# Scores of a gated attention cell made by half-array matmuls, two heads each, with the per-engine orders planned anew

**Trace summary.** The page is one execution under the profiler, slowest core; times in us unless marked ns, Lnnn a source line. Parts: engine busy times, 40 slices in busy tenths (PEclk is TensorE's granted clock), DMA queues, the critical chain, the costliest instruction groups (busy, mean ns, idle before and its releaser), DMA issues.

```text
span 108.7 us, 2159 instructions; the slowest of 8 cores (107.4 to 108.7 us)
## 1 busy us (share of the span) xinstructions
PE 96.9 (89%) x703; PEld 72.3 (67%) x703; DVE 91.3 (84%) x258; ACT 90.4 (83%) x165; POOL 50.6 (47%) x95
## 2 busy tenths in 40 slices
PE   0999899999999999999999998778897599989790
PEld 0999789774757768575895382256566488968680
DVE  0655832999999999999999999999999999999751
ACT  0860889879998999998989598999999999997740
POOL 7934180000008698854778362638127927660000
PEclk9999999999999999999999999999999999999999
DMA  1989999300000000000000000000000000002124
GB/s 8 222 192 309 349 294 246 4 1 6 2 3 3 11 0 0 0 3 0 0 6 0 0 3 0 0 0 0 0 6 0 0 0 0 6 0 100 66 83 146
DMA packets 7187, 5.62 MB, mean 52 GB/s; under 512 B 2680, under 2 KB 6904, under 8 KB 7176
## 3 DMA queue, kind: packets, MB, share of 16 engines
q1 hardware_dynamic: 7072, 5.43, 17.6%
q10 hardware_dynamic: 104, 0.05, 0.5%
HBM read 4.39 MB, written 1.05 MB: 50 GB/s over the span
## 4 chain that ended last, share of the span: by engine, by line
PE 58%; DVE 34%; issue 2%; ACT 2%; POOL 2%; POOLq 0%; DVEq 0%; ACTq 0%
PE score L488 11%; PE bank L502 11%; DVE hid L1421 10%; PE bank L359 7%; DVE hid L1428 7%; DVE mx L1436 6%; PE bank L411 4%; PE bank L590 3%; PE hidden L411 3%; PE bank L397 2%; PE bank L573 2%; PE bank L459 2%; PE bank L438 2%; PE hidden L590 2%; PE bank L478 2%
## 5 line engine op out<-in xcount | busy, mean ns | idle before, releaser
L502 PEld LDWEIGHTS bank<-vals,cmat 128*128 128x128 f32 x128 | 15.4, 192 | 1.6 <-issue 0.5
L488 PE MATMUL score<-q_heads,qk 128*128 128x512 f32 x32 | 16.5, 606 | 0.0
L1097 POOL TENSOR_SCALAR ve<-mv 128x1 f32<-128x1 f32 (+2 forms) x14 | 3.2, 227 | 26.7 <-DVE mv L1351 17.5
L502 PE MATMUL bank<-vals,cmat 128*128 128x33 f32 x128 | 15.2, 273 | 0.0
L536 PE MATMUL hidden<-xt,w1t 128*128 128x256 f16 (+1 forms) x64 | 11.3, 312 | 0.9 <-DVE hid L1428 0.5
L882 ACT ACTIVATE hid<-hidden,conv_bias,tap 128x256 f32<-128x256 f32 (+1 forms) x16 | 10.2, 660 | 1.9 <-PE hidden L536 1.8
L803 ACT ACTIVATE q_heads<-qk 32x512 f32<-32x512 f32 (+1 forms) x20 | 10.8, 539 | 0.2
L1307 DVE SCALAR_TENSOR_TENSOR cmat<-score,decay 128x512 f32<-128x512 f32 x16 | 10.8, 674 | 0.0
L908 ACT ACTIVATE hq<-bank 128x512 f16<-128x512 f16 x16 | 9.2, 611 | 1.7 <-PE bank L573 1.5
L1098 POOL TENSOR_TENSOR rs<-ve,half_neg 128x1 f32<-128x1 f32 (+2 forms) x14 | 9.7, 695 | 1.2
L359 PE MATMUL bank<-ident_f 128*128 128x128 f32 x38 | 7.5, 388 | 2.9 <-POOL ident_h L1073 2.9
(11 more groups left out here) (155 smaller groups left out, 254.9 us busy)
## 6 DMA issues: line engine op xcount, KB each, us to landing
x_in<-in_x SPq DMA_DIRECT2D x2, 512.0 KB, 7.6
ctx_rows<-in_ctx SPq DMA_DIRECT2D x2, 512.0 KB, 9.2
hid<-in_w SPq DMA_DIRECT2D x1, 1024.0 KB, 12.8
hid<-in_w SPq DMA_DIRECT2D x2, 512.0 KB, 11.2
out<-mid SPq DMA_DIRECT2D x2, 256.0 KB, 2.5
out<-mid SPq DMA_DIRECT2D x4, 128.0 KB, 1.9
keys<-parts SPq DMA_DIRECT2D x18, 2.0 KB
ln_row<-in_ln_scale SPq DMA_DIRECT2D x1, 128.0 KB, 9.1
```

The source lines that it names most:

```text
L488: pe.matmul(b_score[:, c, :], qk[:, i, KC + c, :], q_heads[:, i % RING, c].rearrange("p r s -> p (r s)"), start=True, stop=True).then_inc( ...
L502: mm = pe.matmul(b_cell[:, CELL * h:CELL * (h + 1)], cmat[:, i % 2, h // HALF, h % HALF, :], vals[:, i, h, :], start=True, stop=True)
```

**Timings so far.**

| what | value |
|---|---|
| median of 3 runs | 110.7 us |
| span of the profiled execution, slowest core | 108.7 us |
| spans of the 8 cores | 107.4 to 108.7 us |
| granted TensorE clock, mean of each core | 0.998 to 1.000 |
| PE, DVE, ACT, POOL busy | 96.9, 91.3, 90.4, 50.6 us |
| shares of the chain that ended last | PE 58%, DVE 34%, issue 2%, ACT 2%, POOL 2% |

**Computes.**

```python
# the cell, for one sequence; q = layernorm(x), k = v = ctx_1024
ifg = concatenate([q, k, v], -1)
ig = (ifg @ igate_w.T + igate_b).T
fg = (ifg @ fgate_w.T + fgate_b).T
log_f = log_sigmoid(fg)
cs = cumsum(log_f, axis=1)
log_D = where(tril, cs[:, :, None] - cs[:, None, :], -inf) + ig[:, None, :]
max_log_D = max(log_D, axis=-1, keepdims=True)
D_mat = exp(log_D - max_log_D)
qk = einsum('hsd,htd->hst', qh, kh) / sqrt(DH)
C = qk * D_mat
normalizer = maximum(abs(C.sum(-1, keepdims=True)), exp(-max_log_D))
h = einsum('hst,htd->hsd', C / (normalizer + EPS), vh)      # heads joined, then layernorm * ln_scale
x = x + h
# the feed-forward part
z = bit_linear(layernorm(x), w1)                             # 256 -> 1024
z = silu(depthwise_conv1d(z, conv_w, conv_b))                # 3 taps along the sequence
x = x + bit_linear(z, w2)                                    # 1024 -> 256
```

**Modification.**

- `score(i)` makes all eight heads of a sequence by four matmuls. Each uses 64 of the 128 partitions (one half of the array's rows) and 256 columns, two heads; `a` is the half of the partitions and the PSUM bank, `c` the chunk of 128 channels and the half of the bank. One semaphore step follows all four, and `score(i)` waits until both halves of the sequence before are weighed.
- The heads in a bank are now (0, 1, 4, 5) and (2, 3, 6, 7); `exponents`, `values`, `rows` and `head_neg` follow that order through `of_half`, `HEAD_AT` and `head_at`.
- `q_pad` replaces the ring `q_heads` and holds all eight sequences. It is written by two instructions over all 128 partitions for one or two sequences, scaled by `of_slot`, a column of ones and zeros by partition. The clearing of `q_heads` by ScalarE and GpSimd is gone.
- VectorE makes `head_at` and `of_slot` at the start.
- The order of calls is new on all four engines, over the whole kernel.

```diff
@@ -84,6 +84,7 @@
         ident_h = sb("ident_h", [P, P], F16)
         row_of = sb("row_of", [P, GROWS], BF16)
         head_of = sb("head_of", [P, HEADS], BF16)
+        head_at = sb("head_at", [P, HEADS], BF16)
         head_neg = sb("head_neg", [P, HEADS], BF16)
         seq_of = sb("seq_of", [P, SEQS], BF16)
         ones_f = sb("ones_f", [P, P], F32)
@@ -111,7 +112,8 @@
         rs1 = sb("rs1", [P, B], F32)
         xn = sb("xn", [P, B, D], F32)
         qk = sb("qk", [P, B, 2 * KC, S], F32)
-        q_heads = sb("q_heads", [P, RING, KC, HALF, S], F32)
+        q_pad = sb("q_pad", [P, B, KC, 2, S], F32)
+        of_slot = sb("of_slot", [P, 2], F32)
         zmin = sb("zmin", [GROWS, GROUPS, S], F32)
         softp = sb("softp", [GROWS, GROUPS, S], F32)
         csum = sb("csum", [GROWS, GROUPS, S], F32)
@@ -199,7 +201,6 @@
         tap_ready = sem("tap_ready")
         w_rounded = [sem("w1_rounded"), sem("w2_rounded")]
         w_cut = [sem("w1_cut"), sem("w2_cut")]
-        zeroed = sem("zeroed")
         keys_filled = sem("keys_filled")
         rows_filled = sem("rows_filled")
@@ -285,6 +286,12 @@
         SCALE_OF = {n: k for k, seqs in enumerate(SCALED) for n in seqs}
         MAXIMA = [(k, half) for seqs in FFN for half in range(2) for k in range(len(SCALED)) if SCALED[k][0] in seqs]
 
+        HEAD_AT = (0, 1, 4, 5, 2, 3, 6, 7)
+
+        def of_half(ap, a):
+
+            return ap.rearrange("p (c a r) -> p a c r", c=KC, a=2)[:, a]
+
         def tokens(q):
 
             at = FFN[q][0] % SEQS * S
@@ -447,9 +454,7 @@
 
             def exponents(i, c):
 
-
                 g = i // SEQS
-                heads = slice(HALF * c, HALF * (c + 1))
                 if i == 0 and c == 0:
                     pe.wait_ge(masks, 1)
                 if i == 0:
@@ -460,10 +465,9 @@
                 if i < UNPACKED:
                     if i == 0 and c == 0:
                         pe.wait_ge(parts_ready, 1)
-                    at = HEADS * i + HALF * c
                     pe.matmul(dec_bank[c], parts[:, g, 0, :],
-                              row_of[0:STACK, at:at + HALF].unsqueeze(2).broadcast_to([STACK, HALF, S]),
-                              start=False, stop=False)
+                              of_half(row_of[0:STACK, HEADS * i:HEADS * (i + 1)], c).unsqueeze(3).broadcast_to(
+                                  [STACK, KC, 2, S]), start=False, stop=False)
                     depth = STACK
                 else:
                     if c == 0:
@@ -475,18 +479,24 @@
                     pe.wait_ge(rows_filled, 1)
                 if i % SEQS == 0:
                     pe.wait_ge(spread, 2 * g + c + 1)
-                pe.matmul(dec_bank[c], keys[0:depth, i, :], rows[0:depth, g, heads, :].rearrange("p j s -> p (j s)"),
+                pe.matmul(dec_bank[c], keys[0:depth, i, :],
+                          rows[0:depth, g, HALF * c:HALF * (c + 1), :].rearrange("p j s -> p (j s)"),
                           start=False, stop=True).then_inc(exponent, 1)
 
-            def score(i, c):
+            def score(i):
 
                 pe.wait_ge(q_ready, i + 1)
                 if i == 0:
-                    pe.wait_ge(qk_ready, c + 1)
-                if i:
-                    pe.wait_ge(cmat_ready, 2 * (i - 1) + c + 1)
-                pe.matmul(b_score[:, c, :], qk[:, i, KC + c, :], q_heads[:, i % RING, c].rearrange("p r s -> p (r s)"),
-                          start=True, stop=True).then_inc(scores, 1)
+                    pe.wait_ge(qk_ready, UNIT.index((True, 0)) + 1)
+                    pe.wait_ge(qk_ready, 2)
+                else:
+                    pe.wait_ge(cmat_ready, 2 * i)
+                for c in range(KC):
+                    for a in range(2):
+                        half = slice(a * P // 2, (a + 1) * P // 2)
+                        mm = pe.matmul(b_score[:, a, 2 * c * S:2 * (c + 1) * S], qk[half, i, KC + c, :],
+                                       q_pad[half, i, c].rearrange("p r s -> p (r s)"), start=True, stop=True)
+                mm.then_inc(scores, 1)
 
             def values(i):
 
@@ -496,10 +506,10 @@
                     pe.wait_ge(vals_ready, i // SEQS + 1)
                 if i:
                     pe.wait_ge(cell_step, 4 * i)
-                for h in range(HEADS):
-                    if h % HALF == 0:
-                        pe.wait_ge(cmat_ready, 2 * i + h // HALF + 1)
-                    mm = pe.matmul(b_cell[:, CELL * h:CELL * (h + 1)], cmat[:, i % 2, h // HALF, h % HALF, :],
+                for at, h in enumerate(HEAD_AT):
+                    if at % HALF == 0:
+                        pe.wait_ge(cmat_ready, 2 * i + at // HALF + 1)
+                    mm = pe.matmul(b_cell[:, CELL * h:CELL * (h + 1)], cmat[:, i % 2, at // HALF, at % HALF, :],
                                    vals[:, i, h, :], start=True, stop=True)
                 mm.then_inc(cell_psum, 1)
...
@@ -595,145 +605,137 @@
             turn_gate_weights()
             turn_qk(0)
             turn_qk(1)
+            turn_qk(2)
             gate(0)
-            gate(1)
-            turn_qk(2)
             turn_qk(3)
             turn_qk(4)
+            turn_qk(5)
+            gate(1)
             gate(2)
             gate(3)
+            turn_qk(6)
+            turn_qk(7)
             gate(4)
-            turn_qk(5)
-            turn_qk(6)
-            score(0, 0)
-            turn_qk(7)
             gate(5)
             gate(6)
             gate(7)
             exponents(0, 0)
+            score(0)
             exponents(0, 1)
-            score(0, 1)
             exponents(1, 0)
+            turn_floor(0)
             exponents(1, 1)
-            score(1, 0)
-            turn_floor(0)
+            exponents(2, 0)
+            score(1)
             values(0)
-            score(1, 1)
-            score(2, 0)
-            exponents(2, 0)
+            total_weights()
+            exponents(2, 1)
+            score(2)
+            exponents(3, 0)
             values(1)
-            exponents(2, 1)
-            exponents(3, 0)
-            score(2, 1)
-            total_weights()
-            score(3, 0)
             exponents(3, 1)
+            score(3)
+            exponents(4, 0)
             values(2)
-            score(3, 1)
-            score(4, 0)
+            exponents(4, 1)
+            score(4)
+            turn_weights(0, 0)
             values(3)
+            exponents(5, 0)
             turn_floor(1)
...
@@ -769,13 +771,6 @@
                 act.activation(qk[:, pair, half, :], qk_bank[u][:].rearrange("p (k c s) -> p k c s", k=2, c=KC),
                                ACT.Copy).then_inc(qk_ready, 1)
 
-            def clear_heads():
-
-                act.wait_ge(idents, 1)
-                act.activation(q_heads[:, 0:RING // 2].rearrange("p k c r s -> p (k c r s)"),
-                               half_neg[:, 0:1].broadcast_to([P, RING // 2 * KC * HALF * S]), ACT.Copy,
-                               scale=0.0).then_inc(zeroed, 1)
-
             def fill_keys():
 
                 act.wait_ge(selectors, 1)
@@ -787,20 +782,17 @@
 
                 act.wait_ge(selectors, 1)
                 act.activation(rows[STACK:DEEP],
-                               head_of[STACK:DEEP].unsqueeze(1).unsqueeze(3).broadcast_to([PARTS * HEADS, GROUPS, HEADS, S]),
+                               head_at[STACK:DEEP].unsqueeze(1).unsqueeze(3).broadcast_to([PARTS * HEADS, GROUPS, HEADS, S]),
                                ACT.Copy).then_inc(rows_filled, 1)
 
             def spread_heads(i, n):
 
                 act.wait_ge(qk_ready, UNIT.index((False, i // 2)) + 1)
                 if i == 0:
-                    act.wait_ge(zeroed, 2)
-                if i >= RING:
-                    act.wait_ge(scores, 2 * (i + n - 1 - RING) + 2)
-                at = i % RING
-                for r in range(HALF):
-                    rows = slice(DH * r, DH * (r + 1))
-                    ins = act.activation(q_heads[rows, at:at + n, :, r, :], qk[rows, i:i + n, 0:KC, :], ACT.Copy)
+                    act.wait_ge(selectors, 1)
+                for r in range(2):
+                    ins = act.activation(q_pad[:, i:i + n, :, r, :], qk[:, i:i + n, 0:KC, :], ACT.Copy,
+                                         scale=of_slot[:, r:r + 1])
                 ins.then_inc(q_ready, n)
 
             def log_sigmoid(g):
@@ -915,140 +907,139 @@
 
             load_gates()
             act.preload_act_table_set("natural_log_exp_and_others")
-            clear_heads()
-            fill_keys()
+            fill_rows()
             place_gate_weights()
             copy_qk(0)
             copy_qk(1)
-            fill_rows()
             copy_qk(2)
             copy_qk(3)
             copy_qk(4)
+            fill_keys()
+            copy_qk(5)
             spread_heads(0, 1)
             log_sigmoid(0)
-            copy_qk(5)
             copy_qk(6)
+            spread_heads(1, 1)
             copy_qk(7)
-            spread_heads(1, 1)
```

(236 more changed lines are left out.)

199 lines of the change are left out of this document (89 added, 110 removed).

**Predicted.** TensorE and VectorE both bound the score stage, only TensorE is lightened; the first weighing 1.0 to 1.3 us earlier, VectorE's tenths and a tail of 0.5 either way sum to about 1.4 us less: 109.3 us, range 107.6 to 110.9.

**After the run.** Change in run time: +2.2%.

The changed kernel takes 113.5 us (median of 4 runs, 113.3 to 113.6) against 110.8 us before: a ratio of 1.0216 with a 95% interval of 1.0172 to 1.026. It is 2.2% slower, where 109.3 us was predicted; the quotient of the two medians is 1.025. The ratios in this document leave out executions in a slower state, in which the cores of one die fall behind at a lower clock or the time is over 1.5% above the kernel's fastest.

The account below looks back on a forecast made before the run.

Parts of the forecast that it names:

- almost all that TensorE saves in the score stage becomes idle time, at no cost: Score stage, 20 to 60 us: nearly all TensorE and ScalarE save becomes their idle time; VectorE gives back at most some tenths.
- The scores of a sequence: Score matmuls: if two half-array matmuls run side by side, a sequence costs 0.85 to 1.1 us instead of 1.72.
- the first weighing comes 1.0 to 1.3 us earlier: Front: earlier gate activation (0.5 us), norms inside VectorE's wait (0.35) and one score less bring the first weighing, at 25.18, forward.
- VectorE's work is the same, so little is gained behind the first weighing: Score stage: VectorE's arithmetic is unchanged and it stays nearly full, so it carries the earlier start to the end.
- some tenths: Score stage, 20 to 60 us: the most, in us, that VectorE was to give back.
- a tail of up to 0.5 either way: End of the kernel: the new order of the tail may add or lose 0.5 us.
- The strongest rival named: Score stage: one hand-over per sequence adds 0.3 to 0.4 us VectorE wait in seven sequences, 2.5 us; about 112.0; slower 0.13.

**Why the prediction was wrong.**

**The main cause.** The change let TensorE's clock fall to its lower level in two places, and it put work on x ahead of work that did not need x. In the middle, between the last scores and the first feed-forward matmuls, TensorE had so much less to do that the clock was at half for 6.8 us on every core. In front, before the first weighing (VectorE's product of scores and decays), TensorE and ScalarE waited for the normalised x on the cores where x lands late, and the clock fell there too. Both were shown by mending them: with eleven matmuls that compute nothing put into the middle and the first calls in their old order, the changed kernel goes from 1.0216 to 0.9884 of the time before, at full clock on all cores. The matmuls in the middle alone are worth 1.8 points, the old first calls alone 1.1.

**The step that failed: almost all that TensorE saves in the score stage becomes idle time, at no cost.** The time was saved, but it was not free; the prediction had no term for the clock. The scores of a sequence went from 1.72 to 1.06 us as forecast, and the last weighing came 31.6 to 31.9 us after the first instead of 35.2. Then the clock fell from 2.4 to 1.2 GHz on every core, somewhere between 55 and 69 us. On core 1 it fell at 57 us. In 50 to 57 us TensorE had been busy 6.24 of 7 us, against 7.00 on the same core of the kernel before, and no pause was over 0.59 us. The two rows, changed kernel first (PE, PEld, DVE, ACT, POOL, granted clock, DMA share, GB/s):

```profile
50.00:57.00 7.00, 6.24 (x61) 4.99 (x58) 6.63 (x24) 5.41 (x12) 6.39 (x13) 1.00 0.01 2
50.00:57.00 7.00, 7.00 (x65) 5.88 (x64) 6.90 (x27) 6.27 (x14) 5.05 (x10) 1.00 0.01 2
```

On five of the eight cores the half clock met the first matmuls of the feed-forward part, as these lines of TensorE's timeline show (changed kernel, core 3):

```profile
63.49 3.62 PE L546 MATMUL hidden<-xt,w1t 128*128 128x512 f16 x8
```

and the same eight in the kernel before, core 4:

```profile
60.51 1.89 PE L536 MATMUL hidden<-xt,w1t 128*128 128x512 f16 x8
```

On the other three it was nearly or wholly over by then and had slowed the work ahead of them; their first feed-forward matmul started 6.3 us after the last weighing, against 5.0 us on the five. VectorE, which should have been full, stood idle 3.0 us between 50 and 70 us. From the first weighing to the last output the cores needed 81.3 to 82.3 us instead of 80.9; with the eleven matmuls 79.8 to 80.1. That is 1.2 to 2.5 us lost to the clock.

That saving score time is by itself enough to lose the clock was shown on the old kernel: with half of the score columns left out and nothing else changed, it fell to half for 6.8 or 10.2 us between 36.8 and 48.7 us, and the kernel took 112.8 to 113.3 us instead of 110.8. The Trainium skill, "TensorE: Matmul & The Clock Gate", Part 1, says that activity is what releases the throttle and that this clock gate has the two levels 1.2 and 2.4 GHz. The traces here agree on both: a stretch made lighter lost the upper level, and eight matmuls of 512 columns took 3.62 us in the lower state and 1.89 in the upper. The prediction had no rival that named the clock, although the old profile showed it at 1.00 with TensorE full, and although the old kernel already streams matmuls that compute nothing at several places (the calls `keep_warm`, `stream` and `stream_decay`), none of them between the last scores and the first feed-forward matmuls; the changed kernel has one such call there, of two matmuls, and it was not enough.

**The second step that failed: the first weighing comes 1.0 to 1.3 us earlier.** It did on half of the cores, and the metric is the slowest. Where x landed at 4.2 to 5.2 us, the first weighing was at 22.9 to 23.9 us, 1.1 us earlier on average than on the old cores with such an x. Where x landed at 7.6 to 8.3 us it was at 26.9 to 27.2, against 24.3 and 24.8 on the two old cores with such an x. The prediction read one core of the old profile, and put no price on two moves: the memset of the gate weights' tile (`clear`) went behind the first norm of x, and the transposes of the normed x (`turn_qk(2)`) went ahead of the gates. In the old order the gates of the context, which need no x, filled TensorE while x was being normalised. In the new one TensorE waits for the normed x ahead of them (1.71 us idle on the slowest core), and ScalarE for the memset (at most 2.6 us of its 5.83 us of idle time). The first gate matmul came at 13.1 to 14.1 us on these cores instead of 11.2.

Behind it the new order is the shorter one, 12.2 instead of 13.1 us to the first weighing where nothing disturbs it, but these cores also lost the clock for 3.4 us and needed 13.1 to 13.8 us, 0.9 to 1.6 more. With the eleven matmuls in the middle, which change nothing in front, two cores with x at 7.9 and 8.1 us show the same price: 12.1 us with the clock kept, 13.5 with it lost. A late x does not always cost the clock, then, but in each of the eight profiled executions at least two cores have x at 7 us or later. With the old first calls back the front clock was full on all eight cores of the profiled execution and the ratio 1.0107.

**The step that held: VectorE's work is the same, so little is gained behind the first weighing.** VectorE was busy 91.3 us before and 90.6 after. The stretch of the weighings became 3.4 to 3.6 us shorter, but work was moved from between them to behind them: even at full clock, with the eleven matmuls, the first tap of the convolution came 7.0 us after the last weighing, where it came 2.0 us after it before. At full clock the new plan needed 79.8 to 80.1 us behind the first weighing instead of 80.9, a gain of 0.9 where some tenths and a tail of up to 0.5 either way were forecast. Behind the last tap it gained 1.3 us (9.2 us to the last output instead of 10.5), ahead of it it lost 0.4.

**The strongest rival named.** One hand-over per sequence should have cost VectorE 2.5 us of waits. In the changed kernel it costs nothing (0.1 us of idle ahead of the weighings), since the new orders put other work between. The mechanism is real, though: with the new scores in the old orders VectorE waited for them in seven of eight sequences (1.7 us in one of them on core 1, still at full clock), and the kernel took 126.2 us; the clock fell as well there, so the share of the waits is open. So the scores did not fit the old orders as they stood, and the new orders brought the late front with them.

**What stays open.** How much of the middle loss is owed to the lighter scores and how much to the calls behind the last of them: making each score twice left two of eight cores at full clock there and halved the loss on the other six. The old scores in the new orders were not run. Nor was it settled whether VectorE or TensorE set the old pace of the score stage, or which of the two early moves cost the front its time.

**To carry to other kernels.**

When a change takes work off a TensorE that runs full at the upper clock, price the case that the clock falls, and look at what runs where it would; a few matmuls that compute nothing, put into the quiet stretch, are a cheap trial, and here they were worth 1.8%. In every engine's order, put work whose data are already there ahead of work that needs a late load, and read the spread of a load's landing over all cores: the slowest core sets the time, and in the changed kernel it was one whose x was late. Judge a merged hand-over together with its orders: here it cost nothing in the new ones, and the old ones became 13% slower with it.

**What the hardware showed unexpectedly.**

- The clock fell with TensorE hardly idle: on core 1 of the changed kernel it fell at 57 us, and from 50 to 57 us TensorE had been busy 6.24 us, with no pause over 0.59 us.
- Four half-array float32 matmuls of 256 columns took 1.06 us. One after the other they would take 4 x 0.43, 1.72 us, and in two perfect pairs 0.86. Each shows as two instructions. The eight start in four pairs, the two of a pair within 0.01 us, and the pairs follow at 0.32, 0.22 and 0.22 us. Issued twice in a row the group took 1.93 us, 0.87 more. So the two halves of the array work side by side in full, and what a group costs over 0.86 us did not grow with its size; 0.1 us of it lies at the first step. The Trainium skill, "TensorEngine Tiling (Array Packing)", section "Restrictions and Gotchas", has different row tiles write to different PSUM banks; the kernel does so with a bank for each half, and no run here tries one bank for both.
- Two tiny VectorE instructions at the start, 1.10 and 1.02 us long in the kernel before while GpSimd's 1.80 us memset ran, took 0.16 to 0.18 us without it. Both ended within 0.1 us of the memset's end, at 4.66 us against 4.63. That fits a hold-up by the memset, and was argued from the two timelines and not tried by itself.
